# Rotation layer: QR on the matrix in its natural layout, the layer's other work placed between its steps

## The chip, the cores and the metric

One core of one Trainium2 chip runs the whole kernel. The metric is device microseconds of one launch.

## The reference, cut to what matters

Four layers follow one another on x (8 x 256 x 288). Only the first, the rotation layer, is touched by the change. The other three are transformer blocks (attention, MLP, the last with four experts); of them only the modulation vectors ("ada": silu(cond) times a 288 x 1728 matrix, for three layers) are computed within the rotation layer.

```python
def _rotation(cond, W, b):
    v = jax.nn.silu(cond) @ W.T + b                  # W: 2016 x 288
    iu, ju = jnp.triu_indices(D, k=1)                # D = 64
    A = jnp.zeros((cond.shape[0], D, D))
    A = A.at[:, iu, ju].set(v).at[:, ju, iu].set(-v)
    return expm(A)                                   # eight 64 x 64 matrices
U, _ = jnp.linalg.qr(P)                              # P: 288 x 64
R = _rotation(cond, W, b)
z = jnp.einsum('btn,nd->btd', x, U)
z_rot = jnp.einsum('btd,bde->bte', z, R)
x_rot = x + jnp.einsum('btd,nd->btn', z_rot - z, U)
```

## The kernel before

Every engine has its own program, written out by hand; the order on each engine and the waits between them (semaphores) are explicit. The rotation layer has these parts, in this order on TensorE:

- **v.** silu(cond) is transposed (L1280), W comes in one DMA (`l_w0`), is transposed in 48 pieces (L1288), copied out of PSUM by ScalarE (L546), and multiplied (L1295). VectorE adds the bias (L766) and signals `e_vo`; then SyncE writes v into the rows of the upper triangle `aup` with 63 small DMAs (L350).
- **QR by 64 Householder steps.** P is transposed (L1335) into `at_q`, 64 partitions x 288. One step (`qr_step`): TensorE broadcasts row j to all partitions with one matmul against a one-hot column (L1341); ScalarE squares it and sums (L555) and takes the root (L557); VectorE makes the dot products of all rows with it (L811), about a dozen operations on 64 x 1 (L810 to L834), updates the matrix (L836) and stores the vector in `vt_q` (L838 to L840). In VectorE's program `link` puts a semaphore wait after an operation so that the next may read its result. The steps run two to a turn of hardware loops (`qr_turns`): 8 turns with nothing else ("alone"), 7 turns with the 14 terms of the exponential's series (one matmul batch for eight matrices, L1367 and L1370, and L883 on VectorE, per step), 17 turns with one squaring each (L1386, L1389, L1395 on TensorE; two predicated copies, L901 and L903, on VectorE).
- **ada.** In the last four turns of each of the first two groups, and the last twelve of the third, a quarter of the 1728 columns (three k-tiles, L1303) or one k-tile of it is multiplied behind the first step of the turn; VectorE adds the bias (L773). `ada(l)` after each group copies tails (L791), transposes (L1324, L1326) and adds (L795, L796). The weights of the next layer are loaded once these matmuls are through (SyncE waits for `e_mod`, `e_modo`).
- **The tail.** VectorE divides the vectors (L917 to L921), TensorE transposes them back (L1409), forms their Gram matrix (L1413), and a five-round product gives the triangular factor (L1416 to L1426), U (L944 to L947), then `ada(2)`.
- **Applying it.** Four turns over pairs of batches (L957 to L969), followed by the first layer norm and attention.

GpSimd initialises tiles (eight signals of `c_init`, for which ScalarE, VectorE and TensorE wait), splits attention weights behind `e_v`, and MLP weights (`split_mlp(1, 0)`) behind the last ada matmul.

Of the kernel before, what the change touches and what calls it, by code (L numbers as in the profile page):

```python
# [13 lines left out]
P = 128  # L14
KC = 96
# [62 lines left out]
def build(nc, a):  # L78

    ctx = ExitStack()  # L80
    with ctx:  # L81
# [38 lines left out]
        sc_small = sb("sc_small", [D, 26])  # L120
# [61 lines left out]
        v0 = w0_nat[0:B, 0:NSK // C, :].rearrange("p t c -> p (t c)")  # L182
# [24 lines left out]
        sq_junk = early("sq_junk", D, C)[:]  # L207
        dot_junk = at("dot_junk", h32_at, [D, C])[:]
# [10 lines left out]
        q_small = [sc_small[:, i:i + 1] for i in range(26)]  # L219
        (esel, piv, rcol, sdot, sn, sng, y0, sgnh, nb2, pivh, dd, vpiv, uu, ww, nbv, ddv, kcol, krec, dg, rd, ry, rdd, zero, unused, tiny, rcolh) = q_small[:26]  # L220
# [14 lines left out]


# [3 lines left out]
        def next_unit(l, b):  # L240
# [6 lines left out]
            e_silu e_sT e_sTo e_wT e_wTo e_v e_vo e_mod e_modo e_modt e_modT e_modTo  # L247
            q_pT q_vb q_sn q_sq q_at q_vT q_vTo q_g q_no q_n q_u q_uo q_rt q_rtd
# [6 lines left out]
        N_INIT = 8  # L255
# [181 lines left out]
        def _(pool):  # L437

            pool.memset(ident[:], 0.0).then_inc(s["c_ident"], 1)
            pool.memset(smask, 1.0).then_inc(s["c_ident"], 1)  # L440
            pool.wait_ge(s["c_ident"], 2)
            pool.affine_select(out=ident[:], in_=ident[:], compare_op=ALU.not_equal, fill=1.0, base=0,
                               pattern=[[-1, P]], channel_multiplier=1).then_inc(s["c_init"], 1)
            pool.affine_select(out=smask, in_=smask, compare_op=ALU.is_gt, fill=0.0, base=0,
                               pattern=[[1, D]], channel_multiplier=-1).then_inc(s["c_init"], 1)
            pool.memset(v_sb[:], 0.0).then_inc(s["c_init"], 1)
            pool.memset(nmax[:], 0.0).then_inc(s["c_init"], 1)
# [3 lines left out]
            pool.memset(sc_small[:], 0.0).then_inc(s["c_init"], 1)  # L451
# [88 lines left out]
        def _(act):  # L540
            act.wait_ge(s["c_init"], N_INIT)
            act.wait_ge(s["l_cond"], 16)
            act.activation(silu_sb, cond_sb, ACT.Silu).then_inc(s["e_silu"], 1)
            for n in range(12):
                act.wait_ge(s["e_wT"], n + 1)
                act.activation(w0_t[:, n // 4, (n % 4) * 4 * WROWS:(n % 4 + 1) * 4 * WROWS],  # L546
                               ps[0:KC, 1 + n % 4, 0:4 * WROWS], ACT.Copy).then_inc(s["e_wTo"], 1)

            for turns, c0 in ((QR_ALONE, 0), (QR_SERIES, QR_C1), (QR_SQUARED, QR_C2)):
                with act.Fori(0, turns) as m:  # L550
                    act.activation(unused, zero, ACT.Sqrt)
                    for half in range(2):
# [158 lines left out]
        def _(dve):  # L711
# [14 lines left out]
            def end_link():  # L726
                dve.wait_ge(s["d_chain"], chain["base"] + chain["n"])
# [1067 lines left out]
```

## Time and profile before

| | us |
|---|---|
| median of 3 runs | 2094.07 (2092.91 to 2094.34) |
| the profiled execution | 2092.01 |
| its span | 2090.0 |

The page divides the span into 40 slices of 52 us; the rotation layer with its application fills nearly the first nine. TensorE's granted clock is shown as a share of full speed: 0.50 is 1.2 GHz, 1.00 is 2.4 GHz. In a timeline, a row's first number is the start, the second the time that its merged instructions cover; "PE" are matmuls, "PEld" weight loads, "SPq" DMA issues. An operation in 32-bit float shows as two matmul and two load records. A VectorE duration includes latency: the next operation can start before it is over.

### The profile page before, as it was taken

To read this page: it belongs to the slowest core of one execution; us is meant where nothing else is said; L and a number is where in the kernel's file an instruction comes from. 1 tells how busy PE (TensorE), PEld (TensorE's weight loads), DVE (VectorE), ACT (ScalarE), POOL (GpSimd) and SP (SyncE) were. 2 spreads that over 40 slices of the span, in tenths; PEclk is the share of its full clock that TensorE was granted. 3 is DMA by queue.
4 is the path that set the end of the run, shared out by engine and by line. 5 is a ranking of instruction groups with operands and counts; after the bars stand their busy time and mean duration, and the time that the engine had idled before them with its cause. 6 is when DMAs were issued, how large, how long until landed. Compare 5 with 4: busy or idle time off the path is not lost. (4 is left out here: it accounts for less than half of the span.)

```text
span 2090.0 us, 34011 instructions
## 1 busy us (share of the span) xinstructions
PE 1803.2 (86%) x12900; PEld 1429.4 (68%) x12900; DVE 1265.9 (61%) x3820; ACT 822.1 (39%) x1515; POOL 101.2 (5%) x96
## 2 busy tenths in 40 slices
PE   4567777578999889879999899699998999999998
PEld 2144544346777679757776698577776899999997
DVE  3776777535676655667766465676674454564434
ACT  2311111024555445334554443345554344453442
POOL 1100000300000010210000101200000000000000
PEclk8555555577999989979999799699998999999999
DMA  4111000200000011000000110100001121221100
GB/s 133 31 41 40 0 1 0 63 0 1 4 7 7 4 44 35 21 20 4 7 7 4 45 33 11 32 4 7 4 7 43 55 60 61 60 62 58 55 18 23
DMA packets 36063, 58.27 MB, mean 28 GB/s; under 512 B 4475, under 2 KB 30406, under 8 KB 35928
## 3 DMA queue, kind: packets, MB, share of 16 engines
q1 hardware_dynamic: 35928, 56.38, 9.5%
q8 instruction: 96, 1.57, 0.3%
q14 instruction: 39, 0.32, 0.0%
HBM read 53.78 MB, written 2.53 MB: 27 GB/s over the span
## 5 line engine op out<-in xcount | busy, mean ns | idle before, releaser
L1131 DVE TENSOR_TENSOR mid_l<-mid,mid_h 128x512 fp32r<-128x512 f32 x216 | 149.0, 693 | 274.4 <-ACT mid L689 273.6
L1068 DVE TENSOR_REDUCE nmax<-ps 128x4 f32<-128x1024 f32 x192 | 235.0, 1224 | 103.2 <-PE ps L1561 102.4
L688 ACT ACTIVATE mid_h<-ps 128x512 fp32r<-128x512 f32 x216 | 129.4, 599 | 394.8 <-PE ps L1466 394.8
L1714 PE MATMUL ps<-w_h,mid_h 128*128 128x288 f32 x864 | 258.5, 299 | 13.3 <-DVE mid_l L1131 10.7
L620 ACT ACTIVATE p_t<-ps 128x1024 f32<-128x1024 f32 x192 | 196.7, 1024 | 169.8 <-PE ps L1587 169.8
L1714 PE MATMUL ps<-w_h,mid_l 128*128 128x288 f32 x864 | 257.9, 299 | 0.0
L1714 PE MATMUL ps<-w_l,mid_h 128*128 128x288 f32 x864 | 257.8, 298 | 0.0
L1714 PEld LDWEIGHTS ps<-w_h,mid_h 128*128 128x128 f32 x864 | 165.3, 191 | 24.5 <-DVE mid_l L1131 15.4
L1714 PEld LDWEIGHTS ps<-w_l,mid_h 128*128 128x128 f32 x864 | 165.3, 191 | 8.8
L1714 PEld LDWEIGHTS ps<-w_h,mid_l 128*128 128x128 f32 x864 | 165.0, 191 | 0.0
L1587 PE MATMUL ps<-q_r,k_r 32*128 32x256 f32 x768 | 131.2, 337 | 24.9 <-ACT p_t L620 22.6
L1466 PE MATMUL ps<-h_h,w_h 128*128 128x512 f32 x432 | 141.0, 408 | 0.0
L555 ACT ACTIVATE sq_junk<-ps 64x258 f32<-64x258 f32 (+2 forms) x64 | 24.8, 387 | 291.1 <-PE ps L1341 291.1
L1341 PE MATMUL ps<-at_q,sc_small 64*128 64x258 f32 (+2 forms) x128 | 78.3, 712 | 70.3 <-DVE at_q L836 68.0
L1466 PE MATMUL ps<-h_l,w_h 128*128 128x512 f32 x432 | 136.8, 398 | 0.0
L1466 PE MATMUL ps<-h_h,w_l 128*128 128x512 f32 x432 | 136.7, 398 | 0.0
L1600 PE MATMUL ps<-p_t,v_sb 128*32 128x256 f32 x1536 | 112.8, 415 | 23.7 <-ACT p_t L620 23.7
L689 ACT ACTIVATE mid<-ps 128x512 f32<-128x512 f32 x216 | 128.2, 593 | 0.0
L1587 PEld LDWEIGHTS ps<-q_r,k_r 32*128 32x128 f32 x768 | 73.9, 189 | 76.0 <-issue 31.4
L586 ACT ACTIVATE h<-ps,mod_t 128x256 f32<-128x256 f32 x144 | 80.6, 560 | 77.0 <-PE ps L1481 77.0
L1561 PE MATMUL ps<-k_r,q_r 32*128 32x256 f32 x768 | 100.8, 342 | 11.6 <-DVE nmax L1068 9.1
L1587 PE MATMUL ps<-q_lo,k_r 32*128 32x256 f32 x768 | 110.4, 283 | 0.0
(291 smaller groups left out, 3705.5 us busy)
## 6 DMA issues: line engine op xcount, KB each, us to landing
stage<-in_L_cond_w_dram SPq DMA_DIRECT2D x36, 576.0 KB
stage<-in_L_cond_w_dram SPq DMA_DIRECT2D x36, 144.0 KB
gate_a<-mods_scratch SPq DMA_DIRECT2D x24, 144.0 KB, 2.9
gate<-mods_scratch SPq DMA_DIRECT2D x24, 144.0 KB, 3.4
x_sb<-in_x_dram SPq DMA_DIRECT2D x1, 2304.0 KB, 23.1
stage<-in_L_cond_W_fc_dram SPq DMA_DIRECT2D x4, 576.0 KB
out_dram<-x_sb SPq DMA_DIRECT2D x4, 576.0 KB, 3.8
w_nat<-in_L_cond_W_dram SPq DMA_DIRECT2D x1, 2268.0 KB
```

The lines of the kernel that those rows point to most:

```text
L586: last = act.activation(to, src, ACT.Identity, bias=mod_t[0:rows, l, 2 * phase, k, bass.ds(at_, 1)], scale=mod_t[0:rows, l, 2 * phase + 1, ...
L620: act.activation(p_t[:, n % PSLOTS, :, :, :], ps[:, EXACT:EXACT + 2, :].rearrange("p i (m t) -> p i m t", m=LT), ACT.Exp, scale=SCALE).the ...
L688: act.activation(mid_h[:, m % RING, :], ps[:, 2 + m % 2, :], ACT.Gelu_apprx_tanh)
L689: act.activation(mid32[:, m % RING, :], ps[:, 2 + m % 2, :], ACT.Gelu_apprx_tanh).then_inc(s["m_gelu"], 1)
L1068: V.tensor_reduce(nmax[:, :, 2 * p:2 * p + 2, ONE].rearrange("p l i -> p i l"), ps[:, MAXIMA:MAXIMA + 2, :].rearrange("p i (l t) -> p i l ...
L1131: V.tensor_tensor(mid_l[:, m % RING, :], mid32[:, m % RING, :], mid_h[:, m % RING, :], ALU.subtract).then_inc(s["m_lo"], 1)
L1341: pe.matmul(ps[:, 6 + half, c0:C], esel.broadcast_to((D, P)), at_q[:, c0:C], start=True, stop=True).then_inc(s["q_vb"], 1)
L1466: ins = pe.matmul(out, x, y, start=first and i == 0, stop=last and i == len(terms) - 1)
L1561: last = pe.matmul(ps[:, MAXIMA + i, lt * T:(lt + 1) * T], q_r[r, g, lt * P:(lt + 1) * P], k_r[r, g, :], start=True, stop=True)
L1587: last = pe.matmul(ps[:, EXACT + i, m * T:(m + 1) * T], kk[r, g, m * P:(m + 1) * P], qq[r, g, :], start=(n == 0), stop=(n == 2))
L1600: last = pe.matmul(ps[r, OUT, (g % 2) * T:(g % 2 + 1) * T], v_sb[:, b % 2, m, g * HJ + j, :], p_t[:, (t * PAIRS + 2 * g + j // 2) % PSLOTS ...
L1714: last = pe.matmul(ps[:, 4 + i, 0:C], x[:, m % RING, cols], y[slot][:, m, :], start=(m == 0 and j == 0), stop=(m == FT - 1 and j == 2))
```

## The change

The QR works on P as it lies: `a_q`, 96 partitions x 3 k-tiles x 64 columns. A step multiplies column j, broadcast to 96 columns of weights, with columns j to 63 of each k-tile (three accumulating matmuls into bank 6: every partition then holds the dot products and, in column j, the norm), and a one-hot column with tile 0 (bank 7: row j). ScalarE only takes the root, out of PSUM. VectorE's updates cover only the columns behind j. The vector itself stays in column j of `a_q` and `v_top`. All steps are unrolled: no hardware loops are left in this layer before its application. Everything else is cut into pieces called by `between(j)` after each step, on TensorE and VectorE; one squaring is then paired with one QR step, and no longer with two. W comes in four quarters, last first; `aup` rows are written quarter by quarter, last first. P is the first DMA. `ada(2)` lies before the tail instead of behind it, and the vectors are neither divided nor transposed before the Gram matrix.

```diff
-QR_ALONE = 8
-QR_SERIES = TAYLOR // 2
-QR_SQUARED = D // 2 - QR_ALONE - QR_SERIES
+V_AT = (5, 8, 11, 14)
+NORMS = 18
+SERIES = 24
+SQUARES = SERIES + TAYLOR + 1
+ADA_AT = (13, 28, 50)
...
+        def v_q(k):
+            return v_top if k == 0 else a_q[:, k, :]
...
         def _(sp):
+            sp.dma_start(a_q, a["L0_cond_P"].rearrange("(k p) d -> p k d", p=KC)).then_inc(s["l_p"], 16)
...
+            for q in (3, 2, 1, 0):
+                sp.dma_start(w0_nat[:, 4 * q:4 * q + 4, :], w0_rows[:, 4 * q:4 * q + 4, :]).then_inc(s[f"l_w0{q}"], 16)
...
-            sp.wait_ge(s["e_vo"], 4)
+            for i in range(D - 2, -1, -1):
+                n, off = D - 1 - i, row_at[i]
+                if i == D - 2 or off // QUARTER != row_at[i + 1] // QUARTER:
+                    sp.wait_ge(s["e_vo"], 4 - off // QUARTER)
...
         def _(act):
-            act.wait_ge(s["c_init"], N_INIT)
...
+            for j in range(D):
+                act.wait_ge(s["q_d"], j + 1)
+                act.activation(y0, ps[0:KC, 6, j:j + 1], ACT.Sqrt, bias=tiny, scale=1.0).then_inc(s["q_sq"], 1)
+                if j < 12:
...
         def _(dve):
+            dve.wait_ge(s["c_init"], 3)
+            V.memset(tiny, 1e-36).then_inc(s["c_fix"], 1)
+            dve.wait_ge(s["l_p"], 16)
+            V.tensor_tensor(v_top[:, 0:1], a_q[:, 0, 0:1], below[:, 0:1], ALU.mult).then_inc(s["q_at"], 1)
             dve.wait_ge(s["c_init"], N_INIT)
...
+            def qr_step(j):
+                rest, jj = slice(j + 1, D), slice(j, j + 1)
+                norm2, piv = ps[0:KC, 6, jj], ps[0:KC, 7, jj]
+                dve.wait_ge(s["q_r"], j + 1)
+                link(V.tensor_scalar(sgnh, piv, 0.0, -0.5, ALU.is_ge, ALU.add))
+                V.tensor_tensor(half_piv, sgnh, piv, ALU.mult)
+                if j + 1 < D:
+                    V.tensor_copy(row_q[:, rest], ps[0:KC, 7, rest])
                 dve.wait_ge(s["q_sq"], j + 1)
                 start_link(V.reciprocal(ry, y0))
+                V.tensor_scalar(sng, norm2, 1e-36, None, ALU.max)
                 end_link()
+                link(V.scalar_tensor_tensor(nb2, norm2, ry, y0, ALU.mult, ALU.add))
+                V.scalar_tensor_tensor(dd_q[:, jj], half_piv, nb2, sng, ALU.mult, ALU.add)
+                link(V.tensor_tensor(nb, sgnh, nb2, ALU.mult))
...
+                V.reciprocal(rdd, dd_q[:, jj])
+                V.scalar_tensor_tensor(w_q[:, rest], row_q[:, rest], nb, ps[0:KC, 6, rest], ALU.mult, ALU.add)
+                link(V.scalar_tensor_tensor(v_top[:, jj], ident[0:KC, jj], nb, v_top[:, jj], ALU.mult, ALU.add))
+                link(V.tensor_scalar(ws_q[:, rest], w_q[:, rest], rdd, -1.0, ALU.mult, ALU.mult))
+                for k in range(KT):
+                    ins = V.scalar_tensor_tensor(a_q[:, k, rest], ws_q[:, rest], v_q(k)[:, jj], a_q[:, k, rest], ALU.mult, ALU.add)
+                    if k == 0:
+                        start_link(ins)
                 end_link()
+                nxt = slice(j + 1, j + 2)
+                V.tensor_tensor(v_top[:, nxt], a_q[:, 0, nxt], below[:, nxt], ALU.mult).then_inc(s["q_at"], 1)
...
+            def between(j):
...
+                if SERIES <= j < SERIES + TAYLOR:
                     link(V.reciprocal(krec, kcol))
+                    dve.wait_ge(s["x_h"], j - SERIES + 1)
                     V.scalar_tensor_tensor(ex, ps[0:D, 3, :], krec, ident8, ALU.mult, ALU.add).then_inc(s["x_ho"], 1)
...
+                if SQUARES <= j < SQUARES + SQUARINGS:
...
+                    V.copy_predicated(ex.rearrange("p (b d) -> p b d", b=B), mask, ps[0:D, 3, :].rearrange("p (b d) -> p b d", b=B))
...
+                for l, at_ in enumerate(ADA_AT):
+                    if j - at_ in (3, 6, 9, 12):
+                        ada_piece(l, (j - at_) // KT - 1)
+                    if j - at_ == 12:
+                        ada_tails(l)
+                    if j - at_ == 13:
+                        ada(l)
+            for j in range(D):
+                qr_step(j)
+                between(j)
...
-            V.reciprocal(ddv, ddv).then_inc(s["q_rt"], 1)
-            dve.wait_ge(s["q_rtd"], 1)
-            V.tensor_scalar(vt_q, vt_q, ddv, None, ALU.mult).then_inc(s["q_vTo"], 1)
-            dve.wait_ge(s["q_vT"], 1)
-            V.tensor_copy(v_nat, ps[0:KC, 0, 0:KT * D].rearrange("p (k d) -> p k d", k=KT)).then_inc(s["q_vTo"], 1)
...
-            ada(2)
...
         def _(pe):
+            def qr_step(j):
+                pe.wait_ge(s["q_at"], j + 1)
                 for k in range(KT):
+                    last = pe.matmul(ps[0:KC, 6, j:D], v_q(k)[:, j:j + 1].broadcast_to((KC, KC)), a_q[:, k, j:D],
                                      start=(k == 0), stop=(k == KT - 1))
+                last.then_inc(s["q_d"], 1)
+                pe.matmul(ps[0:KC, 7, j:D], ident[0:KC, j:j + 1].broadcast_to((KC, KC)), a_q[:, 0, j:D], start=True, stop=True
+                          ).then_inc(s["q_r"], 1)
...
+            def between(j):
...
+                if j < 12:
+                    q, k = 3 - j // KT, j % KT
+                    pe.wait_ge(s[f"l_w0{q}"], 16)
+                    if j >= 2:
+                        pe.wait_ge(s["e_wTo"], j - 1)
+                    for i in range(4):
+                        last = pe.transpose(ps[0:KC, 1 + j % 2, i * WROWS:(i + 1) * WROWS],
...
+                if 2 <= j < 14:
...
+                    ins = pe.matmul(ps[0:B, 3 + i % 2, 0:QUARTER], s_t[:, k, :], w0_t[:, k, q * QUARTER:(q + 1) * QUARTER],
...
+                if SERIES <= j < SERIES + TAYLOR:
+                    pe.wait_ge(s["x_ho"], j - SERIES + 1)
+                    batches(3, ant, ex).then_inc(s["x_h"], 1)
...
+                if SQUARES <= j < SQUARES + SQUARINGS:
+                    pe.wait_ge(s["x_sqo"], j - SQUARES + 1)
+                    batches(3, ex_t, ex).then_inc(s["x_sq"], 1)
+                    for b in range(B):
+                        bb = slice(b * D, (b + 1) * D)
+                        last = pe.matmul(ps[0:D, 4, bb], ex[:, bb], ex_t[:, bb], start=True, stop=True)
+                    last.then_inc(s["x_sq"], 1)
+                for l, at_ in enumerate(ADA_AT):
+                    if 0 <= j - at_ < 12:
...
+                        ins = pe.matmul(ps[0:B, 2, 0:ADA_PIECE], s_t[:, k, :], ada_w[:, k, q * ADA_PIECE:(q + 1) * ADA_PIECE],
...
+            for j in range(D):
+                qr_step(j)
+                between(j)
```

GpSimd gets one more memset and one more select (for `below`), and clears the small tile third instead of last.

## Rows read from the trace of the kernel before

**Rows 1.** Busy time by stretch: length, PE, PEld, DVE, ACT, POOL, clock, DMA, GB/s.
```profile
125.00:160.00 35.00, 29.19 (x133) 18.48 (x133) 28.78 (x173) 5.27 (x21) 0.00 (x0) 0.50 0.00 0
208.00:289.00 81.00, 58.93 (x296) 39.62 (x296) 61.33 (x387) 14.02 (x57) 0.00 (x0) 0.50 0.01 1
184.00:186.00 2.00, 2.00 (x9) 1.63 (x9) 0.67 (x3) 0.65 (x3) 0.00 (x0) 0.50 0.00 0
```

**Rows 2.** Timeline of the start, up to the first QR step.
```profile
6.80 0.83 DVE L755 COPY ident<-ident 64x64 f32<-64x64 f32 x8
14.04 7.12 PE L1288 MATMUL ps<-ident,w_nat 126*96 126x126 f32 x48 [5.93 <-DMA w_nat<-in_L_cond_W_dram]
33.22 42.92 SPq L350 DMA_DIRECT2D aup<-w_nat  x63
35.09 0.14 DVE L810 COPY sc_small<-at_q 64x1 f32 x1 [1.47 <-ACT sq_junk L555]
```

**Rows 3.** Timeline of one QR step alone.
```profile
49.73 0.14 DVE L813 TENSOR_SCALAR sc_small<-ps 64x1 f32 x1
49.90 0.15 DVE L815 RECIPROCAL sc_small<-sc_small 64x1 f32<-64x1 f32 x1
50.10 0.20 DVE L820 SCALAR_TENSOR_TENSOR sc_small<-sc_small 64x1 f32<-64x1 f32 x1
50.23 0.15 DVE L821 TENSOR_TENSOR sc_small<-sc_small 64x1 f32<-64x1 f32 x1
50.30 0.14 DVE L823 TENSOR_SCALAR at_q<-sc_small 64x1 f32 x1
50.80 0.21 DVE L831 SCALAR_TENSOR_TENSOR sc_small<-sc_small 64x1 f32<-64x1 f32 x1
51.04 0.20 DVE L833 TENSOR_SCALAR sc_small<-sc_small 64x1 f32<-64x1 f32 x1
51.28 0.51 DVE L836 SCALAR_TENSOR_TENSOR at_q<-ps,sc_small,at_q 64x288 f32<-64x288 f32 x1
51.71 0.50 DVE L838 SCALAR_TENSOR_TENSOR vt_q<-ps,ident,vt_q 64x288 f32<-64x288 f32 x1
51.84 1.32 PE L1341 MATMUL ps<-at_q,sc_small 64*128 64x288 f32 x2 [3.29 <-DVE at_q L836]
```

**Rows 4.** Timeline: series update, then a batch, ada, a batch at the other clock.
```profile
127.98 0.74 DVE L883 SCALAR_TENSOR_TENSOR ex<-ps,sc_small,ident 64x512 f32<-64x512 f32 x1
165.16 0.50 PEld L1367 LDWEIGHTS ps<-ex,ant 64*128 64x128 f32 x2 [1.23 <-DVE ex L883]
165.77 1.56 PEld L1370 LDWEIGHTS ps<-ex,ant 64*64 64x64 f32 x14
167.46 4.22 PE L1303 MATMUL ps<-ada_w,s_t 96*8 x6
172.42 0.89 PEld L1370 LDWEIGHTS ps<-ex,ant 64*64 64x64 f32 x14
```

**Rows 5.** Timeline around one squaring.
```profile
299.43 0.71 DVE L901 COPY_PREDICATED ex<-emask,ps 64x512 f32<-64x512 int32 x1
300.05 0.70 DVE L903 COPY_PREDICATED ex_t<-emask,ps 64x512 f32<-64x512 int32 x1
300.80 0.69 PE L1386 MATMUL ps<-ex,ex_t 64*128 64x64 f32 x2 [1.26 <-DVE ex_t L903]
```

**Rows 6.** Timeline of the tail: Gram matrix, the last `ada`, the application's first copy.
```profile
392.34 0.90 PE L1413 MATMUL ps<-v_nat 96*64 96x64 f32 x6 [0.45 <-DVE v_nat L923]
393.28 0.22 DVE L927 TENSOR_TENSOR nsm<-ps,ident 64x64 f32<-64x64 f32 x1 [0.99 <-PE ps L1413]
409.04 1.10 DVE L791 COPY mods_tail<-mods_sb 8x32 f32<-8x32 f32 x12
412.25 0.82 DVE L957 COPY xn<-x_sb 128x576 f32 x2
```

**Rows 7.** DMA issues: size, and us from issue to landing.
```profile
ada_w<-in_L_cond_ada_w_dram SPq DMA_DIRECT2D x1, 1944.0 KB, 11.4
```

More of the change, by code:

```diff
@@ L876, in _ @@
-            link(V.memset(kcol, float(TAYLOR)))
-            V.tensor_copy(ex, ident8).then_inc(s["x_ho"], 1)
-            def series(i, ada_part):
-                for half in range(2):
-                    qr_step((i + QR_ALONE) * 2 + half, half, QR_C1)
+                link(V.scalar_tensor_tensor(nb2, norm2, ry, y0, ALU.mult, ALU.add))
+                V.scalar_tensor_tensor(dd_q[:, jj], half_piv, nb2, sng, ALU.mult, ALU.add)
+                link(V.tensor_tensor(nb, sgnh, nb2, ALU.mult))
+                if j == D - 1:
+                    V.scalar_tensor_tensor(v_top[:, jj], ident[0:KC, jj], nb, v_top[:, jj], ALU.mult, ALU.add).then_inc(s["q_at"], 1)
+                    return
@@ new lines, in qr_step, with batches @@
+                pe.matmul(ps[0:KC, 7, j:D], ident[0:KC, j:j + 1].broadcast_to((KC, KC)), a_q[:, 0, j:D], start=True, stop=True
+                          ).then_inc(s["q_r"], 1)
+            def batches(bank, lhs, rhs):
+                pe.matmul(ps[:, bank, 0:D], lhs[:, 0:P], rhs[:, 0:D], start=True, stop=True)
+                for b in range(1, B):
+                    bb = slice(b * D, (b + 1) * D)
+                    last = pe.matmul(ps[0:D, bank, bb], lhs[:, bb], rhs[:, bb], start=True, stop=True)
+                return last
@@ L1343, in alone @@
-            def alone(m, ada_part):
-                for half in range(2):
-                    qr_step(m * 2 + half, half)
-                    if half == 0:
-                        ada_part()
-            qr_turns(0, QR_ALONE, alone)
-            ada(0)
-            pe.wait_ge(s["l_aup"], 16 * (D - 1))
-            for b in range(B):
-                last = pe.transpose(ps[0:D, 3, b * D:(b + 1) * D], aup[:, b * D:(b + 1) * D], ident[0:D, 0:D])
-            last.then_inc(s["x_up"], 1)
-            pe.wait_ge(s["x_ant"], 1)
@@ L1408, in _ @@
             for k in range(KT):
[L1409 removed]
+                last = pe.transpose(ps[0:D, 0, k * KC:(k + 1) * KC], v_q(k), ident[0:KC, 0:KC])
             last.then_inc(s["q_vT"], 1)
[L1411 to L1414 removed]
```

397 lines of the change are left out of this document (145 added, 252 removed).

## The prediction

> **What bounds the kernel now.** I read the busy times by stretch first, to see that in the rotation layer no engine is full: with the series TensorE is busy 29.2 and VectorE 28.8 of 35 us, with the squarings 58.9 and 61.3 of 81 us, at a granted clock of 0.50, 1.2 GHz [rows 1]. Nothing is a throughput bound there; it is a chain, so I went on to the timeline, and followed one step. A step alone goes from one L1341 to the next; VectorE's part of it ends with L836, and L1341 starts 0.05 us after that ends (51.79 to 51.84) [rows 3]. The page's own chain that ended last names the later layers, whose work starts only when this layer is done; whatever this layer loses or gains I therefore take one to one. The stretch to be replaced runs from the first VectorE step at 35.1 [rows 2] to L927 at 393.3, and the application's first copy is at 412.25 [rows 6].
>
> **Prices.** All from VectorE's starts [rows 3]. A small operation followed by an independent one costs 0.07 (L821 to L823), a scalar_tensor_tensor so 0.13 (L820 to L821). With a wait behind it: tensor_scalar 0.17 (L813 to L815), scalar_tensor_tensor 0.24 (L831 to L833), reciprocal to its user 0.20. Width: L836 over 288 columns takes 0.43 to the next start, so 0.13 plus about 1 ns a column. TensorE at 1.2 GHz: 14 loads of 64 columns in 1.56, 0.111 each; 2 loads of 128 in 0.50, 0.25 each [rows 4]. A load of 96 columns is not shown; halfway between would be 0.18, in proportion to 64 columns 0.167. I take 0.17, ends 0.11 and 0.25. The nearest row to the three dot products is the Gram matrix, also three k-tiles of 96 rows: 0.90 for six, 0.94 until VectorE starts [rows 6]; 0.90 less six times 0.111 leaves 0.23 of tail. Partitions do not enter any of these prices.
>
> **A QR step after.** TensorE, q_at to q_r: eight loads of 0.17 and the tail, 1.5 to 1.6; the moving columns (64 - j, at most 0.107 a pass) hide behind the loads. VectorE, q_r to q_at, without width: sgnh 0.17, half_piv and the row's copy 0.14, reciprocal 0.19, nb2 0.24, dd 0.13, nb 0.18, reciprocal 0.08, w 0.13, v_top 0.24, ws 0.24, three updates 0.39, the next v_top 0.14: 2.27. Six wide operations add 6 ns a remaining column, 0.38 at first, 0.2 on average. Two handovers 0.1. So 4.3 at the start, 4.1 in the middle, 3.85 at the end. The root is off this path: q_d comes two loads earlier, and VectorE needs y0 only 0.3 after q_r. Old steps alone are 4.6 apart (L1341's 1.32 and the 3.29 idle ahead of it [rows 3]). That the squares and dot products leave ScalarE and VectorE is thus partly paid back by eight loads in place of two.
>
> **What it goes beside.** TensorE's work in between(j) has VectorE's 2.5 us as cover; VectorE's has TensorE's 1.5.
> - *Start.* P no longer waits for v. GpSimd has two more small tiles (about 0.4); VectorE's own setup ends at 7.6 now [rows 2], so 8.0 for the first VectorE step instead of 35.1.
> - *Steps 0 to 23*, mean 4.23: 101.5. Steps 2 to 13 carry on TensorE two passes of 504 columns, 0.84 each where six of ada's 432 take 4.3 [rows 4], and four transposes of 126 columns, 0.15 each in the row of 48 [rows 2] and 0.21 by ada's price per column: 2.3 to 2.5, just covered. I add 0.25 for handovers in each of the twelve, 3. At stake if that cover fails: 12 times up to 2.5. The 63 DMAs (42.9 us of SyncE, 0.68 each [rows 2]) start after step 5 instead of 33 us, and the last nine after step 14 (68): done at about 76, needed at step 18, about 84. Nothing queued behind them on SyncE (attention weights, ada weights) is late. Step 23's eight scalings (0.17 each) and a few more on VectorE, some 2.4, stick out by 0.9. Together about 105.5, so 113.5.
> - *Steps 24 to 27.* A batch is 0.61 (L1367's start to L1370's) + 1.56 = 2.2 [rows 4]. 24: 1.4 + 2.2 + ada's k-tile 1.44 = 5.0. 25: on VectorE the series (0.74 and two small ones, 1.1 [rows 4]), an ada piece of 8 x 432 (0.6 by width) and the tails (1.1 [rows 6]), 2.8 against 1.5 of cover, 5.4. 26: ada(0)'s transposes on TensorE, no more than the 2.1 that ada(2) takes behind its copies [rows 6], say 1.3: 4.9. 27: 4.15. Sum 19.5, 133.
> - *Steps 28 to 37.* Batch and k-tile outlast VectorE: 1.4 + 2.2 + 1.44 = 5.0 each, TensorE the bound: 50, 183. The weights for it are asked for in step 25 and take 11.4 [rows 7]; about 15 us pass, so TensorE's wait at step 28, behind which the next dot products are queued, costs nothing by 4 us. Step 38: 4, so 187.
> - *Steps 39 to 55, one squaring each.* 0.61 + 30 loads of 0.111 + 0.2 tail: 4.15. Then VectorE's two copies, 0.62 + 0.70, and handovers: 1.5 [rows 5]; TensorE makes the next step's dot products in that time. So 5.65, TensorE and the copies the bound, VectorE's chain hidden. 17 times: 96; seven k-tiles and ada(1) at 1.3: 10.5. Up to 293.5.
> - *Steps 56 to 63.* Seven of 3.85, the last without its update 2.9: 30, so 323.6.
> - *Tail.* Division, transpose and copy fall away. ada(2)'s additions and the subtraction from ex, 0.7 each, come before the Gram matrix is used: L927's successor at 325.2 against 393.3: -68 [rows 6]. ada(2) behind the tail (409.04 to 412.25) falls away: -3.2. GpSimd's MLP split now reaches further into the application: +1.
>
> Sum: -70 against the profiled execution's 2092.0 (span 2090.0 and 2.0 around it): 2022. The median before is 2.1 higher: **2024**. Ends of the unknown load (0.11, 0.25) move a step by -0.5 and +0.6: over 64 steps -31 and +41. I keep 0.17, as both neighbours are linear in columns to within 12%.
>
> **The rivals.**
> - *TensorE's clock rises.* In steps 24 to 55 TensorE hardly pauses. If it were granted 2.4 GHz: 14 loads then take 0.89 instead of 1.56 [rows 4]; a squaring step becomes 2.5 of TensorE and 1.65 of VectorE with handovers, 4.2 (-25), its extra pieces hide (-10), steps 28 to 37 become VectorE's 3.45 (-15): 1974. For it: the batch at 172.4 ran so, right after a quarter of ada [rows 4]. Against: the row of 184 to 186 has TensorE busy throughout, after an ada quarter too, at 0.50, and the squarings with 73% busy stayed at 0.50 for 81 us [rows 1]. The Trainium skill, "TensorE: Matmul & The Clock Gate", Part 1, has the clock gate open under sustained activity; by that rule the time would be the 1974 of this rival, and the trace agrees only in part. Most of the new filling is again loads with few columns behind them, which is the sort of work of the row at 184. Chance 0.14.
> - *The cover leaks.* TensorE's queue is in order: if a piece in between(j) waits (for W's quarter, ScalarE's copy, x_ho), the next dot products wait too. Full price: 30 in steps 2 to 13, 15 in 13 to 23, 7 in 25 to 27, 9 in 56 to 61: +60, 2084. For it: 2.5 against 2.5 in the first group. Against: each waits for something finished a step earlier. Chance 0.14, mostly at part of its price.
> - *Slower: the eight small matmuls do not overlap.* Place: q_at to q_r, in all 64 steps. If each load waits until the matmul ahead has drained, the price is that of a lone pair, L1386's 0.69 [rows 5]: four times 0.69 = 2.8 instead of 1.5, 64 times 1.3 = +83: 2107. It decides from 1.1 us per step. Against: the Gram matrix, six such in 0.90 [rows 6]. Chance 0.08, which takes in any other cost of that size in each step.
> - *The change doesn't do what it says:* if the first step still waited for v, 27 us would return, 2051. q_at 1 needs only P and three tiles; I count this within the leak.
>
> **How the numbers follow.** Forecast 0.64, with its own range 2005 to 2045; clock 0.14; leak 0.14; slower 0.08. The range 1985 to 2060 takes in a partly risen clock, a leak at half price and most of both ends of the load price; outside lie the full clock (about 0.08), the full leak and the slower case (about 0.12). A difference of 0.2%, 4 us, is about what measurement can tell from none. Faster 0.91, within 0.02, slower 0.07.
>
> **What would show it.** First VectorE step at about 8 us; steps 4.2 apart early, 5.0 in 28 to 37, 5.65 in 39 to 54, 3.85 after 56; PE load records of 96 columns at 0.17; granted clock 0.50 from step 2 to the tail; the Gram matrix at about 324; L957's successor at about 341. Wrong if dot products take over 2 us or under 1.2, if TensorE idles long on DMA or ScalarE in between(j), or if the clock stands at 1.00 in the squarings.

## The result, and the profile after

| | before | after |
|---|---|---|
| median of the runs shown, us | 2094.2 (4 runs) | 2039.84 (2039.11 to 2040.32, 4 runs) |
| profiled execution, us | 2092.0 | 2040.3 |
| span of its core, us | 2090.0 | 2038.6 |
| first QR step's first VectorE instruction, us | 35.09 | 7.81 |
| first scaling behind the Gram matrix, us | 393.28 | 344.08 |
| first copy of the application, us | 412.25 | 360.39 |

The change makes the kernel faster: ratio 0.9735, 95% interval 0.9721 to 0.9749. The forecast was 2024, with 1985 to 2060 as its range; the time lies 16 us above the forecast and inside the range. The chances given were 0.91 for faster.

Busy time, and the clock row of the 40 slices (51 us each, the layer is the first seven), from the page of the changed kernel:

```profile
PE 1833.8 (90%) x13281; PEld 1480.5 (73%) x13281; DVE 1212.1 (59%) x3424; ACT 774.5 (38%) x1347; POOL 101.5 (5%) x98
PEclk9999999969999799799997997799998999999999
```

TensorE's share is 90%. What the clock row says of the layer, 9s throughout, is taken up at the end. The timeline of the start and of the first QR step of the changed kernel, VectorE first, then TensorE (columns as in [rows 2]):

```profile
7.06 0.83 DVE L747 COPY ident<-ident 64x64 f32<-64x64 f32 x8
7.81 0.14 DVE L784 TENSOR_SCALAR sc_small<-ps 96x1 f32<-96x1 f32 x1
...
9.02 0.26 DVE L799 SCALAR_TENSOR_TENSOR w_q<-row_q,sc_small,ps 96x63 f32<-96x63 f32 x1
9.20 0.21 DVE L800 SCALAR_TENSOR_TENSOR v_top<-ident,sc_small,v_top 96x1 f32<-96x1 f32 x1
9.45 0.25 DVE L801 TENSOR_SCALAR ws_q<-w_q,sc_small 96x63 f32<-96x63 f32 x1
9.73 0.28 DVE L803 SCALAR_TENSOR_TENSOR a_q<-ws_q,v_top,a_q 96x63 f32<-96x63 f32 x1
9.93 0.47 DVE L803 SCALAR_TENSOR_TENSOR a_q<-ws_q,a_q 96x63 f32<-96x63 f32 x2
10.32 0.15 DVE L808 TENSOR_TENSOR v_top<-a_q,below 96x1 f32<-96x1 f32 x1
```
```profile
10.52 0.58 PE L1242 MATMUL ps<-a_q,v_top 96*96 96x63 f32 x2 [2.65 <-DVE v_top L808]
10.90 0.85 PE L1242 MATMUL ps<-a_q 96*96 96x63 f32 x4
11.54 0.53 PE L1245 MATMUL ps<-a_q,ident 96*96 96x63 f32 x2
11.86 1.05 PE L1269 MATMUL ps<-ident,w_nat 126*96 126x126 f32 x4
```

The first step begins when VectorE's setup ends, 27.3 us earlier than in [rows 2], where it waited for W. TensorE has the products from 10.52, and VectorE's next step begins at 12.10: 1.58. What starts before the next step on TensorE (L1269, part of W's transposes) lies in VectorE's time. This is the picture that the prediction drew, to 0.1 us.

The tail of the changed kernel, against [rows 6]:

```profile
342.63 0.47 PE L1341 MATMUL ps<-v_top 96*64 96x64 f32 x2
342.90 0.63 PE L1341 MATMUL ps<-a_q 96*64 96x64 f32 x4
```
```profile
343.37 0.67 DVE L886 TENSOR_TENSOR ex<-ex,ident 64x512 f32<-64x512 f32 x1
344.08 0.22 DVE L890 TENSOR_TENSOR nsm<-ps,ident 64x64 f32<-64x64 f32 x1
...
360.39 3.41 DVE L920 COPY xn<-x_sb 128x576 f32 x2
```

The Gram matrix was expected at about 324 and stands at 342.63: the missing time was lost before it. Behind it the layer loses nothing more than expected: 49.2 us are gained at L890, 51.9 at the first copy, 51.4 in the whole span. That first copy takes 3.41 instead of 0.82 [rows 6], as GpSimd now splits weights beside it; by the end of the span the gain is smaller by 0.5.

**Where the 18 us are.** The distances between the starts of successive steps (L784), predicted and measured:

| steps | predicted | measured | more |
|---|---|---|---|
| start | 8.0 | 7.81 | -0.2 |
| 0 to 23 | 105.5 | 112.75 | 7.3 |
| 24 to 27 | 19.5 | 19.0 | -0.5 |
| 28 to 37 | 50.0 | 58.4 | 8.4 |
| 38 | 4.0 | 4.0 | 0 |
| 39 to 55 | 106.5 | 108.0 | 1.5 |
| 56 to 62 | 27.0 | 31.3 | 4.3 |

Nine steps stand out: 16, 19, 22, 31, 34, 37, 53, 56 and 59 are each about 2 us longer than their neighbours (6.24 beside 4.20, 7.16 beside 5.26, 5.92 beside 3.89; 19 and 22 by 2.4 and 2.9, as VectorE's work on the norms and scalings stands ahead there too). They are the steps in which a new quarter of an `ada` product begins. The timeline around step 16, TensorE and then VectorE (a "k-tile" is one of the three parts of 96 rows into which a product's sum is divided; a "bank" is one of the parts of PSUM that TensorE writes its results to):

```profile
75.82 0.52 PE L1245 MATMUL ps<-a_q,ident 96*96 96x48 f32 x2
79.53 1.61 PE L1317 MATMUL ps<-ada_w,s_t 96*8 96x432 f32 x2 [3.19 <-DVE mods_sb L760]
81.07 0.56 PE L1242 MATMUL ps<-a_q,v_top 96*96 96x47 f32 x2
```
```profile
78.82 0.15 DVE L808 TENSOR_TENSOR v_top<-a_q,below 96x1 f32<-96x1 f32 x1
78.89 0.59 DVE L760 TENSOR_TENSOR mods_sb<-ps,ab_sb 8x432 f32<-8x432 f32 x1
82.62 0.15 DVE L784 TENSOR_SCALAR sc_small<-ps 96x1 f32<-96x1 f32 x1 [3.15 <-PE ps L1245]
```

TensorE stands idle for 3.19 us ahead of a k-tile that was meant to run then. The quarter's one PSUM bank must first be emptied by L760, and VectorE reaches L760 only behind the whole of its step 16. By then `v_top` for step 17 is ready (78.97), but TensorE's queue is in order: k-tile first, products after it. The list of TensorE's waits over the layer (waited for: us in total, times, longest) has it in one line, with the ordinary wait for `v_top` below it:

```profile
PE ps L1317 <- DVE mods_sb L760: 24.4, 9, 4.2
PE ps L1242 <- DVE v_top L808: 21.6, 18, 3.2
```

### The profile page after: what moved, and what is told of

It reads as the page before. It is cut to its first block and busy times, and to the rows that moved or that the text cites. A ratio compares the mean times of both kernels' runs of the same rounds, so it can differ in the third digit from the quotient of the medians.

```text
span 2038.6 us, 32967 instructions
## 1 busy us (share of the span) xinstructions
PE 1833.8 (90%) x13281; PEld 1480.5 (73%) x13281; DVE 1212.1 (59%) x3424; ACT 774.5 (38%) x1347; POOL 101.5 (5%) x98
## 5 line engine op out<-in xcount | busy, mean ns | idle before, releaser
L1644 PE MATMUL ps<-w_h,mid_h 128*128 128x288 f32 x864 | 258.4, 299 | 12.3 <-DVE mid_l L1094 9.8
L562 ACT ACTIVATE sc_small<-ps,sc_small 96x1 f32<-96x1 f32 x64 | 16.5, 257 | 300.1 <-PE ps L1242 300.0
L1517 PE MATMUL ps<-q_r,k_lo 32*128 32x256 f32 x768 | 110.4, 283 | 0.0
```

The source lines that it names most:

```text
L562: act.activation(y0, ps[0:KC, 6, j:j + 1], ACT.Sqrt, bias=tiny, scale=1.0).then_inc(s["q_sq"], 1)
L1517: last = pe.matmul(ps[:, EXACT + i, m * T:(m + 1) * T], kk[r, g, m * P:(m + 1) * P], qq[r, g, :], start=(n == 0), stop=(n == 2))
L1644: last = pe.matmul(ps[:, 4 + i, 0:C], x[:, m % RING, cols], y[slot][:, m, :], start=(m == 0 and j == 0), stop=(m == FT - 1 and j == 2))
```

## The experiments

Each is the changed kernel with the edit shown; *start_fixed* adds its edit to *combined*, and *best* to *start_fixed*. The start of step 63 on VectorE is read beside the time, because it is sharper: from there to the end of the span the profiled executions differ among themselves, 1695.9 to 1703.9 us (*no_overlap* left out), though nearly none of the edits touches what stands there. An effect of a few us is therefore judged in the layer. The interval is that of the ratio to the kernel before, in the same runs.

| label | step 63 starts | median, us | ratio, 95% interval |
|---|---|---|---|
| the changed kernel | 341.23 | 2039.84 | 0.9735, 0.9721 to 0.9749 |
| ada_early | 322.82 | 2022.42 | 0.9663, 0.9648 to 0.9678 |
| ada_two_banks | 323.29 | 2023.82 | 0.9663, 0.9648 to 0.9678 |
| split_later | 341.06 | 2044.48 | 0.9757, 0.9742 to 0.9773 |
| combined | 319.83 | 2019.77 | 0.9653, 0.9640 to 0.9666 |
| start_fixed | 317.20 | 2016.99 | 0.9649, 0.9629 to 0.9669 |
| no_overlap | 269.95 | 2154.55 | 1.0292, 1.0275 to 1.0309 |
| double_load | 358.35 | 2058.98 | 0.9837, 0.9817 to 0.9857 |
| burst | 344.65 | 2050.29 (one run) | |
| wider_vector | 353.50 | 2054.71 | 0.9818, 0.9803 to 0.9834 |
| p_late | 350.07 | 2049.63 | 0.9797, 0.9782 to 0.9812 |
| best | 315.91 | 2015.43 | 0.9632, 0.9619 to 0.9645 |

### ada_early and ada_two_banks: is it the wait for the bank?

```diff
-                    if j - at_ in (3, 6, 9, 12):
-                        ada_piece(l, (j - at_) // KT - 1)
+                    if j - at_ in (2, 5, 8, 11):
+                        ada_piece(l, (j - at_) // KT)
```

> One edit: VectorE adds the bias to a quarter of ada one step earlier (steps at+2, 5, 8, 11), right after the quarter's last k-tile instead of one step later. Theory (TensorE, in order, waits at a quarter's first k-tile for VectorE to empty the one PSUM bank, and the next dot products wait behind it): the nine steps 16, 19, 22, 31, 34, 37, 53, 56, 59 become as long as their neighbours, 9 x (0.6 of the addition + 1.44 of the k-tile) = 18.4 us less than the 2039.8 of the changed kernel: 2021.5, 0.965 of the kernel before. Rival A (the addition itself is on the path, wherever it stands): only the k-tiles get cover, 9 x 1.4 = 13 less, 2027. Rival B (the long steps come from GpSimd's or the DMAs' work beside them): 2040.

```diff
-                            pe.wait_ge(s["e_modo"], 4 * l + q)
-                        ins = pe.matmul(ps[0:B, 2, 0:ADA_PIECE], ...
+                            if 4 * l + q > 1:
+                                pe.wait_ge(s["e_modo"], 4 * l + q - 1)
+                        ins = pe.matmul(ps[0:B, (2, 5)[q % 2], 0:ADA_PIECE], ...
```

> The additions stay where they are; the quarters of ada alternate between PSUM banks 2 and 5, so TensorE waits only for the quarter before the last. Theory: same gain as with the earlier addition, 18 us, 2021.5, since it is the wait for the bank that leaves k-tile and addition without cover. Rival A: 13 less, 2027. Rival B: 2040. If this one gains and the earlier addition doesn't, or the other way round, the wait is not the cause.

Step 63 begins 18.41 earlier in the first and 17.94 in the second; the theory said 18.4. The steps 16, 19 and 22 are 4.20, 4.15 and 4.22 long in the first. That its total meets the theory so closely is partly luck: the nine steps gave 18.9, steps 17 and 18 took 1.5 back (the next experiment has the reason), and the others gave 0.9. TensorE with the earlier addition, same place:

```profile
75.83 0.52 PE L1245 MATMUL ps<-a_q,ident 96*96 96x48 f32 x2
76.28 1.61 PE L1317 MATMUL ps<-ada_w,s_t 96*8 96x432 f32 x2
79.03 0.56 PE L1242 MATMUL ps<-a_q,v_top 96*96 96x47 f32 x2 [1.14 <-DVE v_top L808]
```

The k-tile runs from 76.28, inside VectorE's step, and 1.14 us of room is left. In the second kernel the addition stands where it stood, at 78.90, and its 0.59 costs nothing: TensorE's products for the next step run at the same time. So rival A falls as well as rival B. Taken away at either of its ends, the wait takes the 18 us with it.

### split_later and combined: GpSimd beside VectorE

Steps 17 and 18 took 6.26 and 4.65. In both, GpSimd splits the attention weights. The same instruction of VectorE in two steps of the changed kernel, alone (step 16) and beside GpSimd (step 17):

```profile
78.28 0.26 DVE L803 SCALAR_TENSOR_TENSOR a_q<-ws_q,v_top,a_q 96x47 f32<-96x47 f32 x1
78.46 0.44 DVE L803 SCALAR_TENSOR_TENSOR a_q<-ws_q,a_q 96x47 f32<-96x47 f32 x2
...
84.91 1.37 DVE L803 SCALAR_TENSOR_TENSOR a_q<-ws_q,v_top,a_q 96x46 f32<-96x46 f32 x1
86.21 1.00 DVE L803 SCALAR_TENSOR_TENSOR a_q<-ws_q,a_q 96x46 f32<-96x46 f32 x2
```

and GpSimd's subtraction meanwhile:

```profile
84.91 1.31 POOL L489 TENSOR_TENSOR wqk_l<-stage,wqk_h 128x576 fp32r<-128x576 f32 x1
```

The edit, on GpSimd; SyncE's loads for it go behind the second load of `ada_w`:

```diff
+            pool.wait_ge(s["q_at"], 30)
             split_attention(0)
```

> One edit: GpSimd's split of layer 1's attention weights, which runs beside steps 16 to 19, starts at step 29, where TensorE bounds the step; the loads for it move behind ada's second load on SyncE. Theory (VectorE's updates are slower while GpSimd runs its casts and subtractions; step 17 took 6.26 and step 18 4.65 instead of 4.2, and step 16 holds some of it): steps 17 and 18 return to 4.2, 2.5 us less, and steps 29 to 31 don't lengthen as VectorE has 2.6 us of slack there: 2037.3. Rival (steps 17 and 18 are long from something else): 2039.8. Other side: if VectorE's slowed chain outgrows the slack in 29 to 31, the 2.5 us come back there and the time stays 2039.8 with the long steps moved.

Steps 17 and 18 returned to 4.18 each, as expected, and steps 28 and 29 grew to 6.47 and 6.44: step 63 is 0.17 earlier, nothing. That is the case named last, but by two causes. In step 28 TensorE waits 1.14 for `ada_w`, which takes 12.2 us from issue to landing instead of 11.1, as loads for the split now follow it on SyncE; that they are what slows it was not tried by itself. In step 29 VectorE's slowed chain outgrows its room:

```profile
140.37 1.61 PE L1319 MATMUL ps<-ada_w,s_t 96*8 96x432 f32 x2 [1.14 <-DMA ada_w<-in_L_cond_ada_w_dram]
...
148.35 0.54 PE L1244 MATMUL ps<-a_q,v_top 96*96 96x34 f32 x2 [1.11 <-DVE v_top L810]
```
```profile
145.94 1.37 DVE L805 SCALAR_TENSOR_TENSOR a_q<-ws_q,v_top,a_q 96x34 f32<-96x34 f32 x1
147.23 0.99 DVE L805 SCALAR_TENSOR_TENSOR a_q<-ws_q,a_q 96x34 f32<-96x34 f32 x2
```

The median is 4.6 above the changed kernel's; the layer is not where that lies.

The next kernel takes both edits and moves VectorE's setup (L743 to L749) out of the way:

```diff
-            dve.wait_ge(s["c_init"], N_INIT)
-            V.memset(v_sb[:, :, :, :, HD:HD + 1], 1.0).then_inc(s["c_fix"], 1)
...
+                if j == 15:
+                    for b in range(B):
+                        last = V.tensor_copy(ident8[:, b * D:(b + 1) * D], ident[0:D, 0:D])
...
+                if j == 32:
+                    V.memset(v_sb[:, :, :, :, HD:HD + 1], 1.0).then_inc(s["c_fix"], 1)
```

> Earlier addition and later split together, and VectorE's setup (ones column of V, the constant row of o_t, cmp, the eight copies of the identity, 1.9 us) moved out of the way of the first QR step, into steps 15, 32 and 33. Theory: the first step's VectorE work starts when row and dot products arrive at 4.6 instead of 7.81, but its reciprocal waits for ScalarE's root at 5.87, whose table load ends at 5.61: the layer starts 2.3 us earlier. With 18.4 and 2.5: 23 less, 2016.6, 0.963 of the kernel before. Rival: the savings are not additive (W's transposes or the table load hold the first steps): 2019 to 2021.

Step 63 begins at 319.83, 3.0 earlier than with the earlier addition alone, where 4.8 (2.3 and 2.5) were expected. The split's part works here, since the earlier second load of `ada_w` is back in time: steps 17 and 18 are 4.19 and 4.32 instead of 7.13 and 5.23, and 29 grows by 0.5 (34 grows by 0.35, which 35 gives back). The start's part does not. The first step began at 4.67 as expected; step 0 is 0.94 longer, as VectorE waits there for ScalarE's root, also as expected; but step 1 took 6.92:

```profile
16.83 0.15 DVE L777 TENSOR_SCALAR sc_small<-ps 96x1 f32<-96x1 f32 x1 [4.16 <-DMA bias_b<-in_L_cond_b_dram]
```

What was left of the 3.1 saved at the start went into a wait that had always stood there and had been just covered: VectorE waits for W's bias in step 1, four steps before it adds it.

### start_fixed: the wait that came next

```diff
-                    dve.wait_ge(s["l_b0"], 16)
...
                 if j in V_AT:
                     i = V_AT.index(j)
+                    if i == 0:
+                        dve.wait_ge(s["l_b0"], 16)
```

> As the combined kernel, and VectorE's wait for W's bias moved from step 1 to step 5, where the bias is first added. In the combined kernel the first step began at 4.67 us as expected, but step 2 at 16.83 against 16.48 in the changed kernel: VectorE stood 4.16 us in step 1 for the bias's transfer. Theory (the wait for the bias is what is late next at the start): step 2 begins at about 14.2, the last step 2.6 us earlier than in the combined kernel (317.2 instead of 319.83), 2017.2 against the 2019.8 of its median. Rival (TensorE's wait for the next part of W, or ScalarE's copies, takes its place): step 2 at 16.5 or later, nothing gained.

Step 2 begins at 14.19 and step 63 at 317.20. Both numbers were named beforehand.

### no_overlap: is it the placement or the new QR step?

```diff
             for j in range(D):
                 qr_step(j)
-                between(j)
+                if j < NORMS:
+                    between(j)
+            for j in range(NORMS, D):
+                between(j)
```

(on VectorE and on TensorE alike)

> On both engines the QR steps 18 to 63 run one behind the other, and all that stood between them (norms, series, squarings, the rest of ada) follows behind the last one. Theory (the gain of the change is the placement: that work ran in time in which the other engine was busy for QR): the last step begins at 88.9 + 45 x 4.05 = 271 instead of 341; behind it norms 10, series 14 x 3.1, squarings 17 x 5.65, 31 k-tiles of ada of which half of the time is beside VectorE's work 24, their additions, tails and transposes 13, together 186: 116 us more, 2156 (2135 to 2175), slower than the kernel before. Rival (the gain is that of a cheaper QR step, and the placement hides little): at most 50 us more, 2090.

2154.55, 1.0292 of the kernel before: slower than it, though its QR is the new one and starts at 7.81. The steps alone take 4.14 (step 23) to 3.84 (step 62), and step 63 begins at 269.95 (predicted 271). The windows of this kernel over the bare QR steps and over what follows (length, then busy time of PE, PEld, DVE, ACT, POOL):

```profile
88.00:268.00 180.00, 65.67 (x357) 60.21 (x356) 102.36 (x717) 11.57 (x45) 2.90 (x7) 1.00 0.00 1
272.00:462.00 190.00, 156.28 (x892) 103.80 (x891) 59.78 (x225) 0.00 (x0) 0.48 (x1) 1.00 0.12 29
```

In the first stretch TensorE is busy for 66 of 180 us, in the second VectorE for 60 of 190. The placement is worth 115 us against this kernel. The QR step itself is hardly cheaper than the old one, 4.1 against 4.6.

### double_load and wider_vector: which engine sets which step

```diff
+                pe.matmul(ps[0:KC, 7, j:D], ident[0:KC, j:j + 1].broadcast_to((KC, KC)), a_q[:, 0, j:D], start=True, stop=True)
                 pe.matmul(ps[0:KC, 7, j:D], ident[0:KC, j:j + 1].broadcast_to((KC, KC)), a_q[:, 0, j:D], start=True, stop=True
                           ).then_inc(s["q_r"], 1)
```

> The matmul that reads out row j is issued twice in each QR step: one more pair of 96-column passes. Theory (the eight passes of a step cost their loads, about 0.17 each, and overlap): 0.34 to 0.40 in each of the 64 steps, as each waits for the row's matmul or has it in TensorE's queue: 22 to 26 us more than 2039.8, 2063. Rival A (a matmul waits until the one ahead has drained): 0.69, the lone pair's price, 64 times: 44 more, 2084. Rival B (there is slack ahead of VectorE, so that TensorE's time for the products doesn't count everywhere): under 12 more.

```diff
+                V.tensor_tensor(wide_q, below, below, ALU.mult)
+                V.tensor_tensor(wide2_q, below, below, ALU.mult)
```

> Each QR step gets two more VectorE multiplications of 96 x 64 that nobody reads, ahead of the scaled row; by the updates' 0.20 at 63 columns as the upper and the row copy's 0.13 as the lower bound 0.3 to 0.4 for both. Theory (VectorE's chain sets the step only in 0 to 27, 38 and 56 to 62, TensorE in 28 to 37 and 39 to 55, where VectorE has 1.2 us and more to spare): 36 steps longer by 0.3 to 0.4, the others unchanged to 0.05: the last step at 352 to 356 instead of 341.23, 2050 to 2054 in all. Rival (VectorE's chain is part of every step): 63 steps, 19 to 25 more, 2062.

| steps | changed kernel | double_load | wider_vector |
|---|---|---|---|
| 5 | 4.27 | 4.59 | 4.55 |
| 20 | 4.23 | 4.55 | 4.51 |
| 29 | 5.26 | 5.58 | 5.26 |
| 44 | 5.62 | 5.72 | 5.63 |
| 60 | 3.87 | 4.19 | 4.15 |

The extra pair costs 0.32 wherever TensorE's products are on the path, 0.16 a pass: the overlapped price, not the lone pair's 0.69. In 43 to 50 it costs only 0.09, since the products run beside VectorE's two copies; where a k-tile takes that place (51 to 55), they lie open again and it is 0.31 to 0.33. My expectation of 22 to 26 forgot that the prediction itself had put the products beside the copies; 17.1 was measured at step 63 (63 times 0.32 is 20.2; less 8 times 0.23, and 1.4 in steps 18, 23, 25 and 40, which did not grow, 16.9; steps 26 and 41 grew by 0.3 more than 0.32 together). Neither theory's total held, and the price did. The two VectorE instructions cost 0.27 to 0.28 in the steps that VectorE bounds and nothing in 28 to 30 or 39 to 55: 12.3 in all, inside the 11 to 15 expected. They cost 0.27 in 31, 34 and 37 too, where none was expected: there TensorE waits for VectorE's addition. Of the 12.3, 2.5 are what steps 13 and 17 grew above 0.28, both with GpSimd at work beside them. In step 13 the edit pushed the scaling of the row, which has one wide input in SBUF, into a memset of GpSimd; in the changed kernel it is over before that memset (0.24), and an update with two inputs in SBUF meets it unharmed. *wider_vector*, then the changed kernel:

```profile
68.64 1.81 POOL L528 MEMSET wqk_h<- 128x2048 f32 x1 [62.84 <-PE ps L1283]
68.73 1.76 DVE L805 TENSOR_SCALAR ws_q<-w_q,sc_small 96x50 f32<-96x50 f32 x1
```
```profile
65.10 1.81 POOL L526 MEMSET wqk_h<- 128x2048 f32 x1 [59.29 <-PE ps L1279]
65.19 0.27 DVE L803 SCALAR_TENSOR_TENSOR a_q<-ws_q,v_top,a_q 96x50 f32<-96x50 f32 x1
```

### burst: what would the upper clock be worth, and can it be had?

```diff
+                if j == 38:
+                    for i in range(12):
+                        pe.matmul(ps[0:KC, 0, 0:C], ident[0:KC, 0:KC], w0_nat[0:KC, i, :], start=True, stop=True)
```

> Behind step 38 TensorE issues twelve matmuls of 288 columns (two passes each) that nobody reads; nothing else is changed. By the price of the 504-column passes (0.92) they take 12 x 1.06 = 12.7 us. Theory (the squarings' small matmuls don't keep TensorE at its upper clock, and 1.2 GHz is what the layer runs at): steps 41 to 49 stay at 5.3 to 5.6, and the last step begins 12.7 minus the cover of VectorE's chain (at most 2.5), 10 to 13 later, at 351 to 354. Rival (the clock only needs a dense start and then holds): a batch of 14 passes takes 0.9 instead of 1.56, the squaring steps fall to 4.2, and the last step begins at 341 + 12 - 32 = 321.

TensorE's timeline: the burst, the squaring batch of step 39, and that of step 41.

```profile
200.69 8.22 PE L1340 MATMUL ps<-w_nat,ident 96*96 96x288 f32 x24
...
209.81 1.02 PE L1253 MATMUL ps<-ex,ex_t 64*64 64x64 f32 x14
210.68 1.09 PE L1308 MATMUL ps<-ex_t,ex 64*64 64x64 f32 x16
...
218.45 1.75 PE L1253 MATMUL ps<-ex,ex_t 64*64 64x64 f32 x14
220.00 1.91 PE L1308 MATMUL ps<-ex_t,ex 64*64 64x64 f32 x16
```

The windows of the same kernel before and after the fall (the clock is the third number from the end):

```profile
208.70:214.80 6.10, 5.91 (x67) 4.80 (x66) 4.93 (x30) 0.52 (x2) 0.00 (x0) 1.00 0.00 0
216.20:222.00 5.80, 5.65 (x43) 5.29 (x42) 5.24 (x33) 0.26 (x1) 0.00 (x0) 0.50 0.48 109
```

The dense burst brings TensorE to 2.4 GHz, and step 39 takes 3.93 instead of 7.02. From 216.2 on the granted clock is 0.50, step 40 is 5.84 long, partly fast, and ahead of the fall TensorE was busy for 5.91 of 6.10 us. Steps 41 to 49 are as long as ever, and step 63 begins 3.4 later. So neither side's number held: the burst was cheaper than 10 to 13 as part of it ran at the upper clock, and the clock did not hold. The Trainium skill, "TensorE: Matmul & The Clock Gate", Part 1, has the gate open under sustained activity of TensorE; the burst agrees, but the squarings, as densely recorded, did not keep it open, and here the measurement decides.

### p_late: is the early start worth its full length?

```diff
-            sp.dma_start(a_q, a["L0_cond_P"]...)   # first of all
...
             sp.dma_start(bias_b[:], a["L0_cond_b"].partition_broadcast(B)).then_inc(s["l_b0"], 16)
+            sp.dma_start(a_q, a["L0_cond_P"]...)
```

> The transfer of P, 72 KB, is issued behind W and its bias instead of first. The bias landed at 16.8 us, so P lands at about 17. Theory (nothing but P and the setup holds the first step, and all that follows hangs on it one to one): first VectorE step at 17.2 + 0.15 + 1.6 = 19, 11.2 later than 7.81; W's transposes no longer wait, so steps 0 to 23 are as long as before, and the last step begins 11 later, 352.4: 2051. Rival (the early start is partly lost later on, to W's quarters, the bias or ada's weights, which land no earlier for it): the last step moves by less than 8.

P landed at 14.2, not 17, so the first step begins at 16.29, 8.5 later, and step 63 8.84 later. My landing time was wrong; the rule of one to one held, and nothing of the early start is lost further on. Step 0 takes 0.69 longer, and the trace has most of it: ScalarE loads the table for its root behind the step's first products, as in *combined*, and VectorE's reciprocal waits 0.60 for the root. In the changed kernel that table is loaded by 5.60, while VectorE is still at its setup.

```profile
15.76 1.28 ACT L562 ACT_TABLE_LOAD   x1 [12.94 <-PE ps L1242]
17.34 0.16 DVE L789 RECIPROCAL sc_small<-sc_small 96x1 f32<-96x1 f32 x1 [0.60 <-ACT sc_small L562]
```

### best

```diff
-ADA_AT = (13, 28, 50)
+ADA_AT = (13, 28, 51)
...
-                    if j - at_ == 12:
+                    if j - at_ == 11:
                         ada_tails(l)
-                    if j - at_ == 13:
+                    if j - at_ == 12:
                         ada(l)
```

> The kernel with earlier addition, later split, setup out of the way and later bias wait, and one shift more: ada's third piece begins at step 51 instead of 50, its copies and additions one step closer behind it. Theory: a k-tile costs 1.4 in a squaring step, where TensorE is the bound, and nothing in step 62, where VectorE's chain is; so step 50 falls from 7.16 to 5.7, the last step begins at 315.8 instead of 317.20: 2015.6, 0.963 of the kernel before. Rival (step 62 grows by the k-tile, or ada's additions stand later ahead of the Gram matrix): 2017.

Step 50 is 5.62, step 63 begins at 315.91 (315.8 expected), the median is 2015.43, 0.9632 of the kernel before. Its interval, 0.9619 to 0.9645, lies below that of the changed kernel. The edits on top of the change give 24 us.

## Why the prediction was right in its sign and 16 us off in its size

- **Start at 8.0.** 7.81. What sets it, VectorE's setup and not P, was right too: in *combined*, without the setup, the step began at 4.67.
- **A QR step of 4.3 falling to 3.85.** 4.28 in steps 2 to 5, 4.20 at 15, 3.87 at 60. TensorE's part was 1.58 (1.5 to 1.6 said). The load's price, the widest unknown (0.11 to 0.25, 0.17 taken), came out at 0.16 in *double_load*.
- **W's transposes and product in steps 2 to 13 just covered, plus 0.25 in each for handovers.** Covered entirely; of the 3 us of handovers 2.7 did not come.
- **Steps 28 to 37 at 5.0.** 5.26, a term too small by 0.26, or 2.6 in ten steps: up to the next operation's start the k-tile takes 1.54 (152.25 to 153.79) where the sum has 1.44, and the batch 2.30 (149.95 to 152.25) where it has 2.2; the rest is rounding. The row of [rows 4] has 4.22 for six passes, 1.41 a k-tile, and not the 4.3 that the prediction read.
- **ada's second weights in time for step 28 by 4 us.** They were in time by nothing. The load was issued at 130.57, late in step 25, as it too waits for an addition that VectorE makes at its step's end, and TensorE came to its k-tile at 141.73, 11.2 later, with 11.1 for the transfer. That it cost nothing was luck; in *split_later*, with 12.2, it cost 1.14.
- **Squaring steps at 5.65, TensorE and the copies the bound.** 5.62 to 5.63 seven times in a row; 0.28 us more on VectorE changed nothing (*wider_vector*).
- **Steps 56 to 63 at 3.85, ada's k-tiles under VectorE's chain.** 3.88, except where a quarter begins.
- **The step that failed** is the reason given against the rival of the leaking cover: "each waits for something finished a step earlier". It holds for W's parts, for the series and for the squarings. It does not hold for a quarter's first k-tile. `e_modo`, for which TensorE waits there, comes from the addition that VectorE makes in the same step, behind its whole QR chain. Of the rival's stretches, 13 to 23 and 56 to 61 hold five of the nine steps; there k-tile (1.44) and addition (0.6) both lie open, 2.05 in 16, 56 and 59, and 2.5 and 2.9 in 19 and 22, where more of VectorE's work stands ahead of the addition. 31, 34, 37 and 53 lie in steps whose k-tile the sum had charged in full; there it is TensorE's idle time ahead of the k-tile that comes on top, 1.8 to 2.0. In its mechanism the rival came true, at 18 of its 60 us, and at a place that it had not named.
- **GpSimd beside VectorE** was not priced at all: steps 17 and 18, 2.5 us here and 4.0 once the leak ahead of them is gone. The range had room for it, the sum had no term. The Trainium skill, "SBUF — State Buffer", section "SBUF: two separate sides", has VectorE and GpSimd share a port pair as an exclusive lock, held for a whole instruction, which a VectorE operation takes in a two-port mode, or with two SBUF inputs against a GpSimd operation that reads SBUF. For the updates the trace agrees: with two inputs in SBUF they go from 0.26 to 1.37 beside a subtraction of 1.31, ending 0.06 behind it, and keep 0.27 beside a memset. The operations of step 17 on one column that have at most one input in SBUF (L785, L789, L790) keep their 0.15 or less. The row's scaling, with one wide input, does not keep its 0.24: it takes 0.37 beside a cast in step 17 and 1.76 beside the memset in *wider_vector*; whether it ran in a two-port mode no run shows.
- **The tail.** Division, transpose and copy gone, ada(2) ahead of the Gram matrix: 51.9 gained at the first copy against 49.2 at L890, 2.7 for the 3.2 said.
- **The clock.** The rival had it rise in steps 24 to 55; it did not. In the layer the passes keep their durations of 1.2 GHz, 14 in 1.75 at step 43:

```profile
227.36 1.75 PE L1253 MATMUL ps<-ex,ex_t 64*64 64x64 f32 x14
228.90 1.91 PE L1308 MATMUL ps<-ex_t,ex 64*64 64x64 f32 x16
```

The sum of the misses up to the start of step 63, which the prediction had at 320.5 and the trace has at 341.23: nine steps, measured against the same steps of *ada_early*, 18.9; GpSimd 2.5; steps 28 to 37 otherwise 2.9; against it 2.7 in steps 0 to 23 (the handovers that did not come), 0.2 at the start, 0.8 elsewhere. That is 20.7 before rounding. In and behind step 63 two us come back, so 18.6 are left at the Gram matrix and 18.3 in the profiled execution's time (2040.3 against 2022).

Still open: what makes the rest of the program differ by up to 8 us between executions. It was not tried to give the squarings a second pair of tiles; by the rows TensorE would remain the bound there (1.4 of products and 4.15 of batches are 5.55 of 5.63).

## What to carry to other kernels

When work of one engine is laid under another's, follow each wait in it to the instruction that ends it, and ask in which step and behind what that instruction stands in its own engine's queue. A wait satisfied "in the same step" is satisfied at the end of it, and then an in-order queue puts both the work and its wait on the path; issuing the freeing instruction one step earlier, or a second buffer, gives it back. After each saving, look for the wait that had been covered by exactly that time, as the bias was here.

## What the runs showed of the hardware that I had not expected

- **The record of TensorE's clock can be silent at its start.** Up to about 369 us the page of the changed kernel gives 1.00, while durations are those of 1.2 GHz: 14 passes in 1.75 beside a written 1.00 above, the same 1.75 beside a written 0.50 in *burst*, where a change of clock had been recorded by then, and 1.02 at the upper clock. The window of the changed kernel over its squarings:

```profile
208.00:266.00 58.00, 56.68 (x418) 53.19 (x417) 39.20 (x221) 2.83 (x11) 0.00 (x0) 1.00 0.17 37
```

  A mean clock (0.95 here, 0.861 before) is then no measure of a gain: it compares a stretch that was recorded with one that was not. Durations of the same instruction decide.
- **TensorE can be recorded as busy throughout and run at 1.2 GHz.** In that window it is busy for 56.68 of 58 us, with 418 passes, all of 64 moving columns or fewer, and their durations are those of the lower clock.
- **GpSimd slows a VectorE update by up to five times** (0.26 to 1.37), beside a subtraction that reads SBUF, and not beside a memset (0.27). A scaling of one wide row is held by that memset instead (0.24 to 1.76). So it matters which VectorE instruction meets which of GpSimd's, and 0.3 us of added work moved a step into a meeting that held one instruction for 1.5.
